# Block-sparse attention: the causal mask of the turned scores moved from products on TensorE to a minimum on DVE behind the exp

**Trace summary.** One profiled execution on the slowest core, in us unless ns is written; L12 is line 12 of the kernel. 1 busy time (PEld: TensorE's weight loads), 2 busy tenths in 40 slices (PEclk: granted clock), 3 DMA queues, 4 the chain that ended last, 5 costly groups with the idle time before them and its releaser, 6 DMA issues.

```text
span 405.3 us, 8863 instructions
## 1 busy us (share of the span) xinstructions
PE 355.5 (88%) x3517; PEld 214.4 (53%) x3517; DVE 224.7 (55%) x433; ACT 198.0 (49%) x427; POOL 88.4 (22%) x269
## 2 busy tenths in 40 slices
PE   5979989976999999998897999898889899899892
PEld 2434555753667667657453445445555665556551
DVE  6344454547765465757726444354666546546854
ACT  1545545534693775775523333424554453354550
POOL 6042323020100001000016212231333133232321
PEclk9999999996999999999999999999999999999998
DMA  7390000000000000000100100000010000000000
GB/s 236 123 399 3 2 3 2 2 0 0 2 0 1 2 1 2 0 2 14 40 0 2 47 8 28 28 13 15 30 35 21 2 15 2 15 15 4 27 15 26
DMA packets 7450, 11.93 MB, mean 29 GB/s; under 512 B 2025, under 2 KB 4465, under 8 KB 7153
## 3 DMA queue, kind: packets, MB, share of 16 engines
q1 hardware_dynamic: 6720, 10.04, 7.1%
q10 hardware_dynamic: 688, 1.32, 0.9%
HBM read 6.63 MB, written 0.52 MB: 18 GB/s over the span
## 4 chain that ended last, share of the span: by engine, by line
PE 73%; ACT 12%; issue 7%; DVE 4%; DMA 1%; POOL 1%; ACTq 0%; POOLq 0%
PE psum L282 16%; PE psum L338 7%; PE psum L673 7%; PE psum L652 4%; PE psum L317 4%; PE psum L563 4%; PE psum L706 3%; PE psum L291 3%; PE psum L695 3%; ACT probs L757 3%; ACT probs L765 3%; PE psum L684 2%; PE psum L638 2%; PE psum L305 2%; PE psum L351 2%
## 5 line engine op out<-in xcount | busy, mean ns | idle before, releaser
L462 DVE TENSOR_REDUCE maxs<-psum 128x8 f32<-128x1024 f32 x64 | 78.3, 1225 | 93.5 <-PE psum L305 35.7
L388 ACT ACTIVATE probs<-psum 128x1024 f32<-128x1024 f32 x64 | 65.6, 1024 | 108.8 <-PE psum L317 108.8
L282 PE MATMUL psum<-km,qT 32*128 32x512 f32 x256 | 71.0, 634 | 20.6 <-ACT xnT L554 6.5
L291 PE MATMUL psum<-qm,kT 32*128 32x512 f32 x256 | 72.1, 638 | 0.7 <-ACT probs L388 0.7
L282 PEld LDWEIGHTS psum<-km,qT 32*128 32x128 f32 x256 | 20.1, 183 | 35.6 <-issue 20.1
L757 ACT ACTIVATE probs<-psum,maxs 128x128 f32<-128x128 f32 x128 | 34.9, 402 | 4.9 <-DVE maxs L823 4.9
L317 PEld LDWEIGHTS psum<-mrow,sel 32*128 32x128 bf16 x512 | 19.0, 93 | 31.5 <-issue 29.7
L652 PE MATMUL psum<-ctxT,wmat 128*128 128x256 f32 x128 | 34.8, 400 | 0.1
L338 PE MATMUL psum<-probs,vpad 128*32 128x128 f32 x1024 | 34.4, 275 | 0.0
L338 PEld LDWEIGHTS psum<-probs,vpad 128*32 128x32 f32 x1024 | 27.0, 110 | 9.8 <-issue 7.6
L438 POOL CAST mp<-maxs 128x16 bf16<-128x16 f32 x32 | 6.7, 210 | 114.5 <-DVE maxs L462 114.5
(11 more groups left out here) (156 smaller groups left out, 607.7 us busy)
## 6 DMA issues: line engine op xcount, KB each, us to landing
km<-kT SPq DMA_DIRECT2D x30, 64.0 KB, 1.9
wmat<-in_wmat SPq DMA_DIRECT2D x1, 1856.0 KB, 12.8
qm<-qT SPq DMA_DIRECT2D x16, 64.0 KB, 1.9
wmat<-in_wmat SPq DMA_DIRECT2D x1, 1024.0 KB, 7.3
qm<-qT SPq DMA_DIRECT2D x32, 32.0 KB, 1.8
wrow<-in_wrow SPq DMA_DIRECT2D x1, 704.0 KB, 5.2
ctxT<-in_ctxt SPq DMA_DIRECT2D x2, 256.0 KB, 5.3
xnT<-in_xt ACTq DMA_DIRECT2D x2, 256.0 KB, 6.7
```

What stands on the lines that cost most here:

```text
L282: s_mm = e.matmul(bank(j), qT[rg(j), bt(b)], km[L.slot][rg(j), :, bt(b)], start=True, stop=L in (LC, L3), skip_group_check=True)
L291: e.matmul(bank(4 + a), kT[rg(j), M.slot, bt(b)], qm[rg(j), :, bt(b)], start=True, stop=False, skip_group_check=True)
L388: e.activation(probs_of(n, half), bank(4, 2), ACT.Exp, scale=layer(n).scale)\
L462: e.tensor_reduce(maxs[:, n % 2, 8 * half:8 * half + 8], bank(2 * half, 2).rearrange("p (h k) -> p h k", k=P), AX.X, ALU.max, negate=True)\
```

**Old kernel.**

| what | before |
|---|---|
| median of 3 runs | 406.06 us |
| the profiled execution: its time, its span | 407.1 us, 405.3 us |
| PE busy | 355.5 us (88%) |
| DVE busy | 224.7 us (55%) |
| ACT busy | 198.0 us (49%) |
| POOL busy | 88.4 us (22%) |
| mean granted TensorE clock | 0.987 of full speed |
| PE busy between 231 and 282 us | 46.44 of 51 us |
| DVE busy between 231 and 282 us | 23.42 of 51 us |

**Task.**

```python
scores = jnp.einsum('bhqd,bhkd->bhqk', q, kh) / jnp.sqrt(jnp.float32(D))
...
scores = jnp.where(allowed_pos[None, None], scores, NEG)
causal = jnp.triu(jnp.ones((S, S), bool), k=1)
scores = jnp.where(causal[None, None], -jnp.inf, scores)
p = jax.nn.softmax(scores, axis=-1)
out = jnp.einsum('bhqk,bhkd->bhqd', p, vh)
```

**Change tried.** The triangle is no longer added to the turned scores. The second half of `causal` now holds 3e38 where the key is not in the future of the query and 0 where it is. Behind each exp of an L2 item DVE takes the elementwise minimum of the half's probabilities (8 heads, 128 x 1024, float32) with that triangle, which sets those of future keys to 0 and leaves the others. The product with V of an L2 item waits for both minimums in place of both exps. The S scores keep their causal products, so the maxima are those of past keys alone.

```diff
+KEPT = 3e38
...
             if m is not None:
-                if M is L2:
-                    for a in range(2):
-                        e.matmul(bank(4 + a), identB[:, :], causal[:, 1, :].unsqueeze(1).broadcast_to([P, 4, P]),
-                                 start=False, stop=False, skip_group_check=True)
                 e.wait_ge(sem("mT_read"), m + 1)
...
         def pe_V(e, n):
-            e.wait_ge(sem("exp_done"), 2 * n + 2)
+            if layer(n) is L2:
+                e.wait_ge(sem("past_only"), 2 * (n - B) + 2)
+            else:
+                e.wait_ge(sem("exp_done"), 2 * n + 2)
...
+        def dve_past(e, n, half):
+
+            p8 = probs_of(n, half).rearrange("p (h q) -> p h q", q=P)
+            if n == B and half == 0:
+                e.wait_ge(sem("causal"), 2)
+            e.wait_ge(sem("exp_done"), 2 * n + half + 1)
+            e.tensor_tensor(p8, p8, causal[:, 1, :].unsqueeze(1).broadcast_to([P, 8, P]), ALU.min)\
+             .then_inc(sem("past_only"), 1)
...
         def dve_attn(e, steps, lo, hi, even, odd):
             for s in steps:
-                n, n3, n4 = at(s, lo, hi), at(s - 3, lo, hi), at(s - 4, lo, hi)
+                n, n2, n3, n4 = at(s, lo, hi), at(s - 2, lo, hi), at(s - 3, lo, hi), at(s - 4, lo, hi)
                 if n is not None:
                     dve_max(e, n, 0)
+                if n2 is not None and layer(n2) is L2:
+                    dve_past(e, n2, 0)
                 even(s)
                 if n3 is not None:
                     dve_norm(e, n3)
                 if n4 is not None:
                     dve_z(e, n4)
+                if n2 is not None and layer(n2) is L2:
+                    dve_past(e, n2, 1)
                 if n is not None:
                     dve_max(e, n, 1)
                 odd(s)
...
-            e.memset(causal[:, :, :], 0.0).then_inc(p, 1)
-            e.wait_ge(p, 6)
+            e.memset(causal[:, 0, :], 0.0).then_inc(p, 1)
+            e.memset(causal[:, 1, :], KEPT).then_inc(p, 1)
+            e.wait_ge(p, 7)
...
-                    e.affine_select(out=causal[:, 1, :], in_=causal[:, 1, :], compare_op=ALU.is_ge, fill=CAUSAL,
+                    e.affine_select(out=causal[:, 1, :], in_=causal[:, 1, :], compare_op=ALU.is_ge, fill=0.0,
                                     base=0, pattern=[[1, P]], channel_multiplier=-1).then_inc(sem("causal"), 1)
```

**Estimate beforehand.** TensorE was taken to bound the block-sparse stage: 406.06 us, less 6.9 us of causal products off the chain, plus 1.0 us of waiting, gives 400.2 us, range 398.8 to 402.8 us.

**Outcome.** Faster: a run takes 1.1% less time than it did.

| what | before | after |
|---|---|---|
| median, beside the runs of before on the same chip | 406.64 us (6 runs) | 401.51 us (6 runs, 400.89 to 403.87) |
| ratio, 95% interval | | 0.989 (0.9863 to 0.9918) |
| the two again, on another occasion | 407.18 us (11 runs) | 401.84 us (6 runs); 0.9882 (0.9859 to 0.9906) |
| the profiled execution: its time, its span | 407.1, 405.3 us | 403.87, 402.1 us |
| mean granted TensorE clock of it | 0.987 | 0.979 |

The kernel became 5.1 us faster by the medians, 5.3 us on the second occasion. Two of the six first runs, the profiled one among them, took 403.7 to 403.9 us at a granted clock of 0.979, and the other four 400.9 to 401.9 us at 0.985 to 0.989.

What follows compares the result with a forecast made beforehand.

Steps and rivals of the forecast that it cites:

- the pairs lie on the chain at 0.43 us each: Block-sparse stage, turned scores: 16 half steps each have a pair of causal products on TensorE's chain; removing them saves 6.9 us.
- a minimum takes 1.22 us: DVE, block-sparse stage: each of 16 added 128x1024 minimums takes as long as a like multiply, about 19.6 us in all.
- the second minimum of a step ends almost with the start of the product with V: Overlapped step: second minimum ends at 242.75 us, product with V would move to 242.64 us, a wait of 0.1 us.
- the step that was reckoned: Block-sparse step whose maximum ends at 238.90 us; its product with V, begun at 243.51 us, would move 0.87 us earlier.
- about 1 us is given back by waiting: Block-sparse steps: 0.1 to 0.2 us of waiting a step, about 1 us in all, taken off the gain.

**Why the prediction was nearly right.**

The main cause of the outcome: TensorE sets the length of the steps in the block-sparse stage, and the change takes 16 pairs of products off it. With the pairs gone and no minimum in their place the kernel took 398.85 us against 406.27 us, 7.4 us less. About two thirds of that or more stays: the changed kernel took 401.51 us against 406.64 us, 5.1 us less.

- That the pairs lie on the chain at 0.43 us each, 6.9 us in all: right. The pieces of 0.43 us are gone from the chain with nothing behind them, and the kernel without pairs and minimums measured 7.4 us less; the 0.5 us beyond the sum is not accounted for.
- That a minimum takes 1.22 us: right for the typical one, with a median of 1.214 us; the mean was 1.289 us.
- That the second minimum of a step ends almost with the start of the product with V: right. In the step that was reckoned it ended at 242.20 us and V began at 242.49 us. That this is narrow was shown by putting it one place later, behind the second maximum: 412.04 us, 10.7 us more for the same work on DVE, with 8.0 us of waits of V's products for it.
- That about 1 us is given back by waiting: the term that was too small. It measured 2.1 to 2.3 us (7.4 us less the 5.1 to 5.3 us of the changed kernel). The forecast looked at one step and at V alone. In two others the first minimum stands ahead of an addition that empties a projection's bank, and TensorE's next scores wait for that bank: all waits for that addition were 3.4 us against 1.3 us before, and these 2.1 us are about what is given back. V's weight loads waited 1.4 us for minimums, V's products not at all by the profile. With the first minimum ahead of the first maximum, in a pause that DVE had anyway, the waits for the addition were 1.3 us and those of V's weight loads 0.4 us, and the three of six runs at a clock of 0.991 took 399.2 to 399.5 us, as without any minimum. So at full clock it is the place in DVE's order that the minimums cost, and not their work.
- That the time came so near, 401.51 us for a forecast of 400.2 us, is in part luck: the pairs were worth 0.5 us more than their sum and the waits 1.1 to 1.3 us more than was taken off, and the two errors go against each other.
- Not foreseen: a stretch at half clock. In one of two profiled executions of the changed kernel TensorE's granted clock falls from 2.4 to 1.2 GHz at about 221.5 us, at the end of a wait of 1.44 us, for some 3.4 us. The kernel before waits 1.44 us there as well, but its profile shows full clock there, and its runs beside all the experiments lie at 0.983 to 0.991. The changed kernel's lie between 0.979 and 0.991, and its two profiles, with and without the stretch, differ by 1.7 us in span. For the runs without a profile only the mean clock is known, so that theirs fell in the same place is argued. The Trainium skill ("TensorE: Matmul & The Clock Gate", section "What's actually happening") says that the throttled state is the default and that activity releases it. The runs agree as far as they go: with the first minimum ahead of the first maximum, three of six runs lay at 0.975 to 0.979; with products into an unread bank in TensorE's two waits there as well, all five runs stayed at 0.987 to 0.991, and the median was 399.14 us in place of 401.14 us.

Why the clock falls in one execution and not in the next, with the same work, stays open.

**What to carry to other kernels.**

Work moved from a busy engine to an idler one is worth what it frees on the chain, less what it delays there, and that is a matter of its place in the other engine's order: here 16 operations of 1.2 us cost nothing that can be seen in one place (in the runs at full clock), 2 us in the next and some 13 us in a third, where a part may be clock. Look in every step for what stands behind the new operation, not only for what waits for its result. After a gain on TensorE, look at the granted clock again: a wait that was harmless can become a stretch at half clock, and idle products in it can be cheaper. Look too at what else the moved operation now stands beside: here the earlier place traded waits for DVE against waits for GpSimd.

**What the runs showed of the hardware.**

Operations of two SBUF operands on DVE and work on GpSimd held each other up. In the changed kernel the first minimums ran beside two additions of 128x512 on GpSimd (timeline):

```profile
219.38 3.47 POOL L521 TENSOR_TENSOR resid<-x,wrow 128x512 f32<-128x512 f32 x2
220.25 3.67 DVE L472 TENSOR_TENSOR probs<-probs,causal 128x1024 f32<-128x1024 f32 x2
```

The longest minimum took 2.28 us against a median of 1.21 us, and the longest addition 2.24 us against 1.27 us before. A small operation of the normalization on GpSimd (`rstd`), at most 0.24 us in the kernel before, took 1.10 to 1.11 us in three steps in which the second minimum ran beside it. With the first minimum ahead of the maximum, a small cast on GpSimd that takes 0.20 us elsewhere took 1.28 us, as long as the minimum beside it:

```profile
217.50 1.28 POOL L442 CAST mp<-mres 128x16 bf16<-128x16 f32 x1
217.51 1.22 DVE L472 TENSOR_TENSOR probs<-probs,causal 128x1024 f32<-128x1024 f32 x1
```

The cast is part of the split that TensorE waited 0.91 us for, so here it cost time. The Trainium skill ("GPSIMD Engine Reference", section "1. Specifications") says that GpSimd's SBUF interfaces are shared with VectorE and contended by DVE instructions with two SBUF inputs; these rows agree.
